# State-space block of a fused layer stack: another order and split of the scan preparation

## Chip, cores and metric

The kernel runs on one core of a Trainium2 chip. The metric is the device time of one execution in microseconds, as the median of several runs; the profile is of one further execution. Engines are named as in the profile: PE is TensorE, PEld its weight loads, DVE VectorE, ACT ScalarE, POOL GpSimd.

## What is computed

The program is a stack: a deformable convolution, a bidirectional gated scan, a two-directional selective state-space block, a mixture of experts, a conformer-like block with attention, and a second mixture of experts. The change lies in the state-space block and in one line of the normalisations that all the later blocks use. Cut to that block (length 256, 4 sequences, so 1024 positions; width 64, inner width 128, 16 states, rank 16 for dt):

```python
def _mamba(x, in_proj_w, conv_w, conv_b, x_proj_w, dt_proj_w, dt_proj_b, A_log, Dvec, out_proj_w):
    xs, z = jnp.split(x @ in_proj_w.T, 2, axis=-1)
    xs = silu(causal_conv(xs, conv_w) + conv_b)
    dbc = xs @ x_proj_w.T
    dt = jax.nn.softplus(dbc[..., :DT_RANK] @ dt_proj_w.T + dt_proj_b)
    Bm, Cm = dbc[..., DT_RANK:DT_RANK + D_STATE], dbc[..., DT_RANK + D_STATE:]
    dA = jnp.exp(dt[..., None] * -jnp.exp(A_log))
    dBu = dt[..., None] * Bm[:, :, None, :] * xs[..., None]
    _, hs = jax.lax.associative_scan(combine, (dA, dBu), axis=1)   # h = dA * h + dBu
    y = jnp.einsum('blds,bls->bld', hs, Cm) + xs * Dvec
    return (y * jax.nn.silu(z)) @ out_proj_w.T

y_fwd = _mamba(xn, *fp)                          # xn: x after two layer normalisations
y_bwd = jnp.flip(_mamba(jnp.flip(xn, 1), *bp), 1)
out = y_fwd + y_bwd + xn_first
```

## The kernel before

The kernel is written engine by engine: each block of code is one engine's queue, worked off in the order in which it stands, and every hand-over is a semaphore that one engine raises and another waits for. So the order around the change is set by hand. Everything lies in SBUF from the start (eight loads); tiles are 128 partitions by 1024 positions, and four PSUM tensors of two banks each, PA to PD (psum_a to psum_d in the profile), are shared by all stages. `room` and `room2` are two large SBUF areas that the tiles of a stage are cut from.

The state-space block runs in this order. Direction 0 is the forward one, 1 the backward one; n numbers states, 0 to 15 for direction 0 and 16 to 31 for direction 1.

- Normalisation of x2 in two halves of four tiles: VectorE takes moments (L742, L745), GpSimd forms the root with `rstd` (L242 to L249; in the merged form two variants at once, 8 columns), VectorE normalises (L762), TensorE transposes (L1237), ScalarE and VectorE write m_in (L465, L776), the first into rows 0 to 63, the second, shifted by one position, into rows 64 to 127. GpSimd then computes the residual m_res (L263, L264, L321).
- Input projection and convolution as one product with the combined weight m_w (L1249), in half columns for both directions; ScalarE forms half and tanh (L476, L477), VectorE xs (L784).
- The product with x_proj (L1256) gives B, C and the 16 rows of dt's rank. ScalarE copies these rows to m_dtr (L483) and B, C to m_bc in bf16 (L484); TensorE projects dt with the bias as a 17th row (L1262). VectorE takes the remainder of B and C (L789) and GpSimd splits it into further bf16 parts (L328, L329).
- Softplus of both directions: Abs, Exp (L488, L490), three steps on VectorE (L794 to L797), Ln (L493, after a table load). z: product (L1269), tanh (L496, after another table load), m_z (L806).
- dt and dt times xs of direction 0 on VectorE (L801, L803), of direction 1 on GpSimd (L342, L344).
- Per state: TensorE spreads row n of B over PSUM (L1281, PA or PD in turn) and of C (L1289, PC); VectorE multiplies by dtx (`drive`, L815) and scans (`scan`, L823); ScalarE copies C (L505) and takes the exponential of dt (L508); GpSimd multiplies the state by C (`weigh`, L352); TensorE sums these products in PB (`gather`, L1296). A scan waits for the product of two states before, which reads its buffer (semaphore m_hc, raised by 4 at the start and by 1 with each product). After state 16, and at the end, `output` (L836, L839) adds D and multiplies by m_z.

## Time and profile before

| | us |
|---|---|
| median of 3 runs | 526.09 |
| lowest, highest | 525.41, 526.39 |
| the profiled execution | 527.04 |
| its span, first to last instruction | 525.3 |
| PE busy | 388.0 (74%) |
| DVE busy | 342.2 (65%) |
| POOL busy | 199.5 (38%) |
| ACT busy | 167.5 (32%) |
| mean granted clock of TensorE | 0.782 of full speed |

In the chain that ended last PE has 26% of the span and DVE 21%; the rest is spread over many short pieces. Busy shares are means over stages with different limits, so they say little on one stage. The granted clock is given as a share of 2.4 GHz: 0.50 is 1.2 GHz. A product of f32 tiles with 512 columns stands in the trace as two records.

### The profile page before, as it was taken

The page shows a single profiled execution, that of the slowest core. Times are in us where ns is not written, and L with a number is a line of the kernel's source. Part 1 is how long each engine was busy: PE and PEld are TensorE (multiplying, and loading weights), DVE is VectorE, ACT ScalarE, POOL GpSimd, SP SyncE. Part 2 cuts the span into 40 slices and gives each one's busy share as a digit, 9 for nine tenths or more (in the row PEclk, how much of TensorE's full clock was granted, in tenths as well). Part 3 has the DMA queues.
Part 4 walks back from the last instruction along what each step waited for, and adds up shares of the span by engine and source line. Part 5 has one row for each costly group of instructions (what it writes and reads, how often), then busy time and mean ns, then how long its engine had stood idle before and what let it go on. Part 6 is the DMA issues. An engine that isn't in the chain of part 4 may idle for free.

```text
span 525.3 us, 4976 instructions
## 1 busy us (share of the span) xinstructions
PE 388.0 (74%) x1590; PEld 206.0 (39%) x1590; DVE 342.2 (65%) x702; ACT 167.5 (32%) x251; POOL 199.5 (38%) x166
## 2 busy tenths in 40 slices
PE   3989974479387876878767996468798393856994
PEld 1358851233032332323245442154555172344442
DVE  3174535356899999999854269565456788574356
ACT  2266422038655555356301001211443100501000
POOL 4085940315366666466626002531344402230000
PEclk9979995577569999799975998555569577555998
DMA  8400000000000000000000000000000000000000
GB/s 350 181 1 1 2 2 0 0 0 2 0 0 0 0 0 0 0 0 0 0 2 0 0 1 0 1 0 0 2 0 2 0 1 1 0 0 1 0 1 20
DMA packets 1460, 7.50 MB, mean 14 GB/s; under 512 B 288, under 2 KB 672, under 8 KB 928
## 3 DMA queue, kind: packets, MB, share of 16 engines
q1 hardware_dynamic: 1440, 7.24, 3.5%
q8 instruction: 11, 0.18, 0.1%
q14 instruction: 9, 0.07, 0.0%
HBM read 6.98 MB, written 0.26 MB: 14 GB/s over the span
## 4 chain that ended last, share of the span: by engine, by line
PE 26%; DVE 21%; issue 7%; POOL 4%; ACT 2%; DVEq 0%; POOLq 0%; PEldq 0%
PE psum_a L1392 3%; PE psum_b L1392 3%; POOL ln_r L249 2%; DVE room L1055 2%; PE psum_d L1424 2%; DVE ln_out L762 2%; DVE ln_stats L742 2%; PE psum_a L1339 2%; DVE ln_aff L932 1%; PE psum_c L1470 1%; DVE psum_a L815 1%; DVE psum_d L815 1%; PE psum_d L1359 1%; PE psum_d L1408 1%; PE psum_c L1408 1%
## 5 line engine op out<-in xcount | busy, mean ns | idle before, releaser
L352 POOL TENSOR_TENSOR room<-room 128x1024 f32<-128x1024 f32 x32 | 75.4, 2355 | 45.7 <-DVE room L823 40.2
L1296 PE MATMUL psum_b<-room,pack_g 128*128 128x512 f32 x128 | 63.3, 620 | 5.8 <-POOL room L352 3.1
L242 POOL TENSOR_SCALAR ln_ve<-ln_mv 128x4 f32<-128x4 f32 x24 | 6.2, 259 | 146.5 <-DVE ln_mv L745 146.4
L505 ACT ACTIVATE room<-psum_c 128x1024 f32<-128x1024 f32 x32 | 32.7, 1023 | 54.8 <-PE psum_c L1289 54.7
L1339 PE MATMUL psum_a<-pack_g,ln_out 128*64 128x128 f32 (+1 forms) x48 | 13.7, 428 | 38.6 <-DVE ln_out L762 38.6
L823 DVE TENSOR_TENSOR_SCAN room<-room,psum_a 128x1024 f32<-128x1024 f32 x16 | 36.6, 2287 | 4.0 <-DVE psum_a L815 2.7
L823 DVE TENSOR_TENSOR_SCAN room<-room,psum_d 128x1024 f32<-128x1024 f32 x16 | 36.6, 2287 | 3.0 <-DVE psum_d L815 2.9
L1296 PEld LDWEIGHTS psum_b<-room,pack_g 128*128 128x128 f32 x128 | 25.2, 199 | 29.4 <-issue 16.9
L508 ACT ACTIVATE room<-room,m_a 128x1020 f32<-128x1020 f32 x32 | 36.4, 1136 | 0.0
L281 POOL TENSOR_TENSOR room<-room 128x768 f32<-128x768 f32 x8 | 22.6, 2838 | 20.7 <-ACT room L420 14.2
L249 POOL TENSOR_TENSOR ln_r<-ln_ve,pack_g 128x4 f32<-128x4 f32 (+1 forms) x24 | 27.8, 1159 | 2.0
L1339 PEld LDWEIGHTS psum_a<-pack_g,ln_out 128*64 128x64 f32 (+1 forms) x48 | 7.0, 148 | 47.7 <-DVE ln_out L762 33.6
L383 POOL TENSOR_TENSOR room<-room,c_r 128x1024 f32<-128x1024 f32 x8 | 15.1, 1893 | 27.6 <-DVE c_r L1020 27.6
L1281 PE MATMUL psum_a<-m_bc,pack_low 128*128 128x512 bf16 x32 | 10.9, 427 | 18.5 <-DVE room L823 13.5
L652 DVE TENSOR_TENSOR room<-room 128x1536 f32<-128x1536 f32 x8 | 19.9, 2530 | 6.4 <-PE psum_b L1163 4.3
L1289 PE MATMUL psum_c<-m_bc,pack_low 128*128 128x512 bf16 x64 | 21.3, 418 | 1.5 <-DVE room L806 1.2
L396 ACT ACTIVATE room<-psum_a,pack_gc 64x512 f32<-64x512 f32 x8 | 6.2, 774 | 47.2 <-PE psum_a L1339 47.2
L396 ACT ACTIVATE room<-psum_a 128x512 f32<-128x512 f32 (+1 forms) x6 | 3.6, 595 | 54.9 <-PE psum_a L1339 54.9
L1172 PE MATMUL psum_d<-room 128*64 128x128 f32 x288 | 19.9, 279 | 0.0
L815 DVE TENSOR_TENSOR psum_a<-room,psum_a 128x1024 f32<-128x1024 f32 x16 | 19.3, 1209 | 0.8 <-POOL room L342 0.8
L815 DVE TENSOR_TENSOR psum_d<-room,psum_d 128x1024 f32<-128x1024 f32 x16 | 19.3, 1206 | 0.0
L1281 PE MATMUL psum_d<-m_bc,pack_low 128*128 128x512 bf16 x32 | 10.5, 413 | 11.8 <-DVE room L823 11.8
(326 smaller groups left out, 837.0 us busy)
## 6 DMA issues: line engine op xcount, KB each, us to landing
pack_gc<-in_gc SPq DMA_DIRECT2D x1, 1593.0 KB, 13.7
pack_gm<-in_gm SPq DMA_DIRECT2D x1, 1196.0 KB, 10.3
pack_gm<-in_gm SPq DMA_DIRECT2D x1, 1192.0 KB, 16.0
pack_g<-in_g SPq DMA_DIRECT2D x1, 1113.5 KB, 6.0
pack_g<-in_g SPq DMA_DIRECT2D x1, 851.0 KB, 8.0
pack_gx<-in_gx SPq DMA_DIRECT2D x1, 640.5 KB, 3.6
out<-room SPq DMA_DIRECT2D x2, 128.0 KB, 2.4
pack_low<-in_low SPq DMA_DIRECT2D x1, 224.0 KB, 7.9
```

What stands on the lines that cost most here:

```text
L249: pool.tensor_tensor(out, root, cst("power").unsqueeze(2).to_broadcast(shape), ALU.pow).then_inc(sem("ln_r"), 1)
L281: pool.tensor_tensor(samp[:, t % 4, 6:9], hy, hx, ALU.mult).then_inc(sem("samp_pool"), 1)
L352: pool.tensor_tensor(m_hc[:, k % 2], m_h[:, k % 2], m_cs[k], ALU.mult).then_inc(sem("m_hc"), 1)
L505: act.activation(m_cs[k], PC[:, :], ACT.Copy).then_inc(sem("m_cs"), 1)
L508: act.activation(m_da[:, d, k % 2].rearrange("p (b l) -> p b l", l=HW)[:, :, lo:hi], m_dt[:, d].rearrange("p (b l) -> p b l", l=HW)[:, :, ...
L815: dve.tensor_tensor((PA, PD)[slot][:, :], m_dtx[:, d], (PA, PD)[slot][:, :], ALU.mult)\
L823: dve.tensor_tensor_scan(m_h[:, slot, order], m_da[:, d, slot, order], (PA, PD)[slot][:, order], 0.0, ALU.mult, ALU.add).then_inc(sem("m_h ...
L1281: last = pe.matmul((PA, PD)[slot][:, h * 512:(h + 1) * 512], pick[:, bass.ds(s, 1)].to_broadcast([P, P]), m_bc[:, d, h * 512:(h + 1) * 512 ...
L1289: last = pe.matmul(PC[:, h * 512:(h + 1) * 512], pick[:, bass.ds(s + DS, 1)].to_broadcast([P, P]), m_bc[:, d, h * 512:(h + 1) * 512], star ...
L1296: last = pe.matmul(PB[:, h * 512:(h + 1) * 512], ident, m_hc[:, slot, h * 512:(h + 1) * 512], start=first, stop=last_one, skip_group_check ...
L1339: last = pe.transpose(PA[0:cols, t * P:(t + 1) * P], src(t), ident)
L1392: last = pe.matmul((PA, PB)[f][:, columns(h)], cst(f"e_w1{m}")[:, j * F + f * P:j * F + (f + 1) * P], e_x[:, j, columns(h)], start=False, ...
```

## The change

- dt is no longer projected in two steps. A combined weight m_wc (x_proj's dt rows times dt_proj, one small product per direction, copied by ScalarE) multiplies xs directly (`dt_raw`); the bias is a one-row product into the same bank ahead of it (`dt_bias`). m_dtr and its copies go.
- Direction 0's convolution, dt and softplus come first. The softplus is written in another form: Ln gets its 1 + exp as a bias, and the correction (m_one) and the positive part (m_pos) are formed apart. The half of xs moves from ScalarE to VectorE.
- The z products alternate between the directions; direction 1 reads the shifted copy in rows 64 to 127 and has its weight there. The table for Ln and Exp is loaded once, behind z's tanh, and the scan's exponentials use it too.
- Direction 1's B, C and dt products come behind z. Its Abs, Relu, Exp and Ln stand on ScalarE between the exponentials of the first states; its remaining steps, and m_res with the plain root that only m_res needs (`plain_root`), stand on GpSimd in 14 pieces, one behind each product of states 0 to 13 (`beside`). VectorE waits for direction 1's dt and dtx ahead of state 16.
- GpSimd now raises m_hc by 4 behind both splits of B and C and direction 0's dt.
- `rstd` in the merged form computes only the variant that VectorE waits for (4 columns); in the first pair of the attention block the other one, for c_n, follows as `plain_root`.
- Table loads of ScalarE are written out by hand, four as before.

Longer runs of removed lines, and a few helpers like `shape` and `exps` that only wrap lines shown above, are left out:

```diff
-        m_exp, m_one, m_log = part(6 * N, 2, N), part(8 * N, 2, N), part(10 * N, 2, N)
+        m_exp = [part(i * N, N) for i in (6, 12)]
+        m_one = [part(i * N, N) for i in (8, 5)]
+        m_log = [part(i * N, N) for i in (10, 4)]
+        m_pos = [part(i * N, N) for i in (9, 13)]
...
+                i, out = (1, 2) if merged else (0, second)
+                scale, shift = (1.0 + EPS, EPS * EPS) if merged else (1.0, EPS)
+                then(pool.tensor_scalar(ln_ve[:, i, half(h)], ln_mv[:, second, half(h), 1], scale, shift, ALU.mult, ALU.add))
+                power(ln_r[:, out:out + 1, half(h)], ln_ve[:, i:i + 1, half(h)], HALF).then_inc(sem("ln_r"), 1)
...
+            def plain_root():
+                pool.wait_ge(sem("ln_r"), norms[0])
+                then(pool.tensor_scalar(ln_ve[:, 0], ln_mv[:, 0, :, 1], EPS, None, ALU.add))
+                then(power(ln_r[:, 0:1], ln_ve[:, 0:1], T))
...
+            def split(d):
                 pool.wait_ge(sem("m_rest"), d + 1)
-                if d == 1:
+                if d == 0:
+                    pool.wait_ge(sem("m_da_edge"), 2)
+                else:
                     pool.wait_ge(sem("m_bc"), 1)
                 then(pool.tensor_copy(m_bc[64:128, d], m_rest[64:128, d]))
                 pool.tensor_tensor(m_bc[96:128, d], m_rest[96:128, d], m_bc[96:128, d], ALU.subtract)\
                     .then_inc(sem("m_bc"), 1)
-            pool.wait_ge(sem("m_dtx"), 1)
-            pool.wait_ge(sem("m_bc"), 2)
+            pool.wait_ge(sem("m_xs"), 4)
             for d in range(2):
                 edge = 0 if d == 0 else HW - 1
                 pool.memset(m_da[:, d].rearrange("p s (b l) -> p (s b) l", l=HW)[:, :, edge:edge + 1], 0.0)\
                     .then_inc(sem("m_da_edge"), 1)
-
-            pool.wait_ge(sem("m_log"), 2)
-            pool.wait_ge(sem("m_da_edge"), 2)
+            for d in range(2):
+                split(d)
+            pool.wait_ge(sem("m_bc"), 2)
+            pool.wait_ge(sem("m_dt"), 1)
             pool.sem_inc(sem("m_hc"), 4)
...
+            def beside(n):
+                h, t = columns(n % 2), m_dt[:, 1, columns(n % 2)]
+                if n < 2:
+                    pool.wait_ge(sem("m_exp"), 2)
+                    pool.wait_ge(sem("m_bc"), 2)
+                    pool.tensor_scalar(m_one[1][:, h], m_exp[1][:, h], 1.0, 1.0, ALU.add, ALU.subtract).then_inc(sem("m_late"), 1)
+                elif n < 4:
+                    pool.wait_ge(sem("m_pos"), 2)
+                    pool.tensor_tensor(t, m_pos[1][:, h], m_exp[1][:, h], ALU.add).then_inc(sem("m_late"), 1)
+                elif n < 6:
+                    pool.wait_ge(sem("m_late"), n - 1)
+                    pool.tensor_tensor(t, t, m_one[1][:, h], ALU.subtract).then_inc(sem("m_late"), 1)
+                elif n < 8:
+                    pool.wait_ge(sem("m_log"), 2)
+                    pool.wait_ge(sem("m_late"), n - 1)
+                    pool.tensor_tensor(t, t, m_log[1][:, h], ALU.add).then_inc(sem("m_late"), 1)
+                    if n == 7:
+                        pool.wait_ge(sem("m_late"), 8)
+                        pool.sem_inc(sem("m_dt"), 1)
+                elif n < 10:
+                    pool.tensor_tensor(m_dtx[:, 1, h], t, m_xs[:, 1, h], ALU.mult).then_inc(sem("m_late"), 1)
+                    if n == 9:
+                        pool.wait_ge(sem("m_late"), 10)
+                        pool.sem_inc(sem("m_dtx"), 1)
+                elif n == 10:
+                    plain_root()
+                elif n == 11:
+                    then(pool.tensor_tensor(m_res[:], x2[:], every_c(ln_mv[:, 0, :, 0]), ALU.subtract))
+                elif n == 12:
+                    then(pool.tensor_tensor(m_res[:], m_res[:], every_c(ln_r[:, 0]), ALU.mult))
+                elif n == 13:
+                    pool.tensor_tensor(m_res[:], m_res[:], x2[:], ALU.add).then_inc(sem("m_res"), 1)
+            for n in range(DS):
+                weigh(n, n % 4)
+                beside(n)
...
-            pair(merged=True)
...
+            def decayed(d):
+                act.wait_ge(sem("m_dt_psum"), d + 1)
+                if d == 1:
+                    act.wait_ge(sem("m_z"), 2)
+                act.activation(m_exp[d], dt_bank[d][:, :], ACT.Abs).then_inc(sem("m_abs"), 1)
+                if d == 1:
+                    act.activation(m_pos[1], dt_bank[d][:, :], ACT.Relu).then_inc(sem("m_pos"), 1)
+                act.wait_ge(sem("m_abs"), d + 1)
+                act.activation(m_exp[d], m_exp[d], ACT.Exp, scale=-1.0).then_inc(sem("m_exp"), 1)
+            def logarithm(d):
+                act.wait_ge(sem("m_exp"), d + 1)
+                if d == 1:
+                    act.wait_ge(sem("m_bc"), 1)
+                act.activation(m_log[d], m_exp[d], ACT.Ln, bias=1.0).then_inc(sem("m_log"), 1)
+            def both(d):
                 act.wait_ge(sem("m_x_psum"), d + 1)
-                act.activation(m_dtr[32:32 + DTR, d], (PB, PC)[d][32:32 + DTR, :], ACT.Copy).then_inc(sem("m_dtr"), 1)
                 act.activation(m_bc[:, d], (PB, PC)[d][:, :], ACT.Copy).then_inc(sem("m_bc_first"), 1)
...
+            for n in range(3):
+                shape(n)
+            decayed(0)
+            shape(3)
+            both(0)
             for d in range(2):
                 act.wait_ge(sem("m_z_psum"), d + 1)
...
+                act.activation(m_z_tanh[:, d], (PA, PD)[d][:, :], ACT.Tanh, scale=0.5).then_inc(sem("m_tanh"), 1)
+            act.preload_act_table_set("natural_log_exp_and_others")
+            logarithm(0)
+            both(1)
...
+            act.wait_ge(sem("m_dt"), 1)
+            exps(0, 0, 0)
+            decayed(1)
+            act.wait_ge(sem("m_c_psum"), 1)
+            act.wait_ge(sem("m_hc"), 1)
+            act.activation(m_cs[0], PC[:, :], ACT.Copy).then_inc(sem("m_cs"), 1)
+            decay(1, 0, 1)
+            logarithm(1)
+            for k in range(2, 4):
+                decay(k, 0, k)
+            with act.Fori(1, DS // 4) as i:
...
+            for n in range(3):
+                shaped(n)
+            dve.wait_ge(sem("m_exp"), 1)
+            step(dve.tensor_scalar(m_one[0], m_exp[0], 1.0, 1.0, ALU.add, ALU.subtract))
+            shaped(3)
+            dve.scalar_tensor_tensor(m_pos[0], PD[:, :], 0.0, m_exp[0], ALU.max, ALU.add).then_inc(sem("m_pos"), 1)
+            rest(0)
+            settle()
+            dve.wait_ge(sem("m_pos"), 1)
+            then(dve.tensor_tensor(m_pos[0], m_pos[0], m_one[0], ALU.subtract))
             for d in range(2):
...
+                dve.wait_ge(sem("m_tanh"), 4 + d + 1)
+                dve.scalar_tensor_tensor(m_z[:, d], m_z_tanh[:, d], 1.0, (PA, PD)[d][:, :], ALU.add, ALU.mult).then_inc(sem("m_z"), 1)
             dve.wait_ge(sem("m_log"), 1)
-            dve.tensor_tensor(m_dt[:, 0], m_log[:, 0], m_exp[:, 0], ALU.add).then_inc(sem("m_dt"), 1)
+            dve.tensor_tensor(m_dt[:, 0], m_log[0], m_pos[0], ALU.add).then_inc(sem("m_dt"), 1)
             dve.wait_ge(sem("m_dt"), 1)
             dve.tensor_tensor(m_dtx[:, 0], m_dt[:, 0], m_xs[:, 0], ALU.mult).then_inc(sem("m_dtx"), 1)
-            for d in range(2):
-                dve.wait_ge(sem("m_tanh"), 4 + d + 1)
-                dve.scalar_tensor_tensor(m_z[:, d], m_z_tanh[:, d], 1.0, (PB, PC)[d][:, :], ALU.add, ALU.mult).then_inc(sem("m_z"), 1)
+            rest(1)
...
+            pe.wait_ge(sem("loaded_g1"), 16)
+            for d in range(2):
+                last = pe.matmul(PC[:, d * DI:(d + 1) * DI], cst(f"m_w_xr{d}", 0, DTR), cst(f"m_w_dt{d}", 0, DTR),
+                                 start=True, stop=True)
+            last.then_inc(sem("m_wc_psum"), 1)
+            pe.wait_ge(sem("cleared"), 4)
+            def dt_bias(d):
+                for h in range(2):
+                    pe.matmul((PD, PB)[d][:, columns(h)], cst(f"m_w_dt{d}", 32, 33), m_row, start=True, stop=False)
+            dt_bias(0)
...
+            def dt_raw(d):
+                for h in range(2):
+                    pe.wait_ge(sem("m_xs"), 2 * d + h + 1)
+                    last = pe.matmul((PD, PB)[d][:, columns(h)], m_wc[:, d], m_xs[:, d, columns(h)], start=False, stop=True)
+                last.then_inc(sem("m_dt_psum"), 1)
+            def both(d):
+                for h in range(2):
+                    pe.wait_ge(sem("m_xs"), 2 * d + h + 1)
+                    last = pe.matmul((PB, PC)[d][:, columns(h)], cst(f"m_w_x{d}"), m_xs[:, d, columns(h)], start=True, stop=True)
+                last.then_inc(sem("m_x_psum"), 1)
+            for n in range(3):
+                convolved(n)
+            dt_raw(0)
+            convolved(3)
+            both(0)
+            pe.wait_ge(sem("m_abs"), 1)
+            pe.wait_ge(sem("m_pos"), 1)
+            for h in range(2):
                 for d in range(2):
...
+                    last = pe.matmul((PA, PD)[d][:, columns(h)], cst("m_w_z", C * d, C * d + C),
+                                     m_in[C * d:C * d + C, 2 * h:2 * h + 2, 3 - d:3 - d + HW], start=True, stop=True)
+                    if h == 1:
+                        last.then_inc(sem("m_z_psum"), 1)
+            both(1)
+            pe.wait_ge(sem("m_bc_first"), 1)
+            pe.wait_ge(sem("m_rest"), 1)
+            dt_bias(1)
+            dt_raw(1)
...
                 if first:
-                    pe.wait_ge(sem("m_z"), 2)
+                    pe.wait_ge(sem("m_bc_first"), 2)
+                    pe.wait_ge(sem("m_rest"), 2)
```

ScalarE in the scan preparation, from the first B and C copy to the second z tanh. Before:

```order
L484 ACTIVATE m_bc<-psum_b 128x1024
L483 ACTIVATE room<-psum_c 16x1024
L484 ACTIVATE m_bc<-psum_c 128x1024
L488 ACTIVATE room<-psum_d 128x1024
L490 ACTIVATE room<-room 128x1024
L488 ACTIVATE room<-psum_a 128x1024
L490 ACTIVATE room<-room 128x1024
L493 ACT_TABLE_LOAD
L493 ACTIVATE room<-room 128x1024 x2
L496 ACT_TABLE_LOAD
L496 ACTIVATE room<-psum_b 128x1024
L496 ACTIVATE room<-psum_c 128x1024
```

Now, from the first Abs (L531) on; L535 is Exp, L541 Ln, L554 z's tanh, L565 a state's exponential, L533 Relu:

```order
L531 ACTIVATE room<-psum_d 128x1024
L535 ACTIVATE room<-room 128x1024
L524 ACTIVATE room<-psum_c,m_cb_half 128x512
L545 ACTIVATE m_bc<-psum_b 128x1024
L554 ACTIVATE room<-psum_a 128x1024
L554 ACTIVATE room<-psum_d 128x1024
L555 ACT_TABLE_LOAD
L541 ACTIVATE room<-room 128x1024
L545 ACTIVATE m_bc<-psum_c 128x1024
L565 ACTIVATE room<-room,m_a 128x4x255
L531 ACTIVATE room<-psum_b 128x1024
L533 ACTIVATE room<-psum_b 128x1024
```

Direction 1's Abs, Relu and Exp have moved behind the first state's exponential, and one table load stands between z's tanh and Ln.

TensorE from the convolution on, before (L1249 convolution, L1256 B, C and dt rows, L1262 dt, L1269 z, L1281 first spread):

```order
L1249 MATMUL psum_b<-m_in,m_w 128x512 x2
L1249 MATMUL psum_c<-m_in,m_w 128x512 x2
L1249 MATMUL psum_b<-m_in,m_w 128x512 x2
L1249 MATMUL psum_c<-m_in,m_w 128x512 x2
L1256 MATMUL psum_b<-room,pack_g 128x512 x2
L1256 MATMUL psum_c<-room,pack_g 128x512 x2
L1262 MATMUL psum_d<-room,pack_g 128x512 x2
L1262 MATMUL psum_a<-room,pack_g 128x512 x2
L1269 MATMUL psum_b<-m_in,pack_g 128x512 x2
L1269 MATMUL psum_c<-m_in,pack_g 128x512 x2
L1281 MATMUL psum_a<-m_bc,pack_low 128x512 x2
```

Now (L1348 convolution, L1355 dt, L1361 B and C, L1373 z, L1327 bias, L1393 first spread):

```order
L1348 MATMUL psum_c<-m_in,m_w 128x512 x2
L1355 MATMUL psum_d<-room 128x512 x2
L1348 MATMUL psum_c<-m_in,m_w 128x512 x2
L1361 MATMUL psum_b<-room,pack_g 128x512 x2
L1373 MATMUL psum_a<-m_in,pack_g 128x512
L1373 MATMUL psum_d<-m_in,pack_g 128x512
L1373 MATMUL psum_a<-m_in,pack_g 128x512
L1373 MATMUL psum_d<-m_in,pack_g 128x512
L1361 MATMUL psum_c<-room,pack_g 128x512 x2
L1327 MATMUL psum_b<-room,pack_g 128x512 x2
L1355 MATMUL psum_b<-room 128x512 x2
L1393 MATMUL psum_a<-m_bc,pack_low 128x512 x2
```

Direction 0's dt product stands in the middle of the convolution, z alternates between two banks, and direction 1's products stand between z and the first spread.

GpSimd around the first state, before (L328, L329 split, L336 edges of the decay, L342, L344 direction 1's dt and dtx; the products follow in a loop):

```order
L328 CAST m_bc<-room 64x1024
L329 TENSOR_TENSOR m_bc<-room,m_bc 32x1024
L328 CAST m_bc<-room 64x1024
L329 TENSOR_TENSOR m_bc<-room,m_bc 32x1024
L336 MEMSET room 128x8 x2
L342 TENSOR_TENSOR room<-room 128x1024
L344 TENSOR_TENSOR room<-room 128x1024
```

Now (L356 product, L364 and L367 pieces of direction 1's softplus):

```order
L344 MEMSET room 128x8 x2
L337 CAST m_bc<-room 64x1024
L338 TENSOR_TENSOR m_bc<-room,m_bc 32x1024
L337 CAST m_bc<-room 64x1024
L338 TENSOR_TENSOR m_bc<-room,m_bc 32x1024
L356 TENSOR_TENSOR room<-room 128x1024
L364 TENSOR_SCALAR room<-room 128x512
L356 TENSOR_TENSOR room<-room 128x1024
L364 TENSOR_SCALAR room<-room 128x512
L356 TENSOR_TENSOR room<-room 128x1024
L367 TENSOR_TENSOR room<-room 128x512
```

Ahead of the scan only the splits and the edges are left; one piece follows each product.

## Rows read from the trace of the kernel before

**Rows 1.** Windows: start:end, length, busy time and count of each engine, granted clock.

```profile
98.20:142.70 44.50, 29.43 (x56) 10.80 (x56) 27.79 (x46) 23.31 (x27) 19.68 (x17) 0.65 0.00 1
110.00:112.00 2.00, 2.00 (x4) 0.76 (x3) 0.00 (x0) 0.00 (x0) 0.00 (x0) 0.50 0.00 0
114.00:116.00 2.00, 2.00 (x6) 0.81 (x5) 0.96 (x2) 1.30 (x3) 0.00 (x0) 1.00 0.00 0
```

**Rows 2.** Timeline, first normalisation: start, busy us, engine, line, operation, tiles, count.

```profile
99.74 0.20 POOL L244 TENSOR_SCALAR ln_ve<-ln_mv 128x4 f32<-128x4 f32 x1
...
100.02 1.67 POOL L249 TENSOR_TENSOR ln_r<-ln_ve,pack_g 128x8 f32<-128x8 f32 x1
101.73 1.11 DVE L762 TENSOR_SCALAR ln_out<-x,ln_mv,ln_r 128x128 f32<-128x128 f32 x4 [1.55 <-POOL ln_r L249]
...
104.17 3.89 DVE L762 TENSOR_SCALAR ln_out<-x,ln_mv,ln_r 128x128 f32<-128x128 f32 x4 [1.33 <-POOL ln_r L249]
104.21 1.05 POOL L263 TENSOR_TENSOR m_res<-x,ln_mv 128x512 f32<-128x512 f32 x1
```

**Rows 3.** Lines by form, GpSimd: busy us, mean ns of one, idle before.

```profile
L249 POOL TENSOR_TENSOR ln_r<-ln_ve,pack_g 128x4 f32<-128x4 f32 x20 | 21.1, 1057 | 1.7
...
L271 POOL TENSOR_SCALAR room<-pack_gx,gn_grp,gn_rstd 128x256 f32<-128x256 f32 x4 | 5.0, 1265 | 6.2 <-DVE gn_shift L622 6.2
```

**Rows 4.** Timeline, TensorE: the first convolution, at low and at high clock.

```profile
109.22 3.46 PE L1249 MATMUL psum_b<-m_in,m_w 128*128 128x512 f32 x4 [0.62 <-DVE m_in L776]
...
112.51 1.88 PE L1249 MATMUL psum_c<-m_in,m_w 128*128 128x512 f32 x4
```

**Rows 5.** Timeline, TensorE: an earlier stage, matmuls on rows 0-63 and 64-127.

```profile
21.99 0.69 PE L1136 MATMUL psum_c<-pack_g,room 64*128 64x512 f32 x1
22.01 0.69 PE L1136 MATMUL psum_d<-pack_g,room 64*128 64x512 f32 x1
```

**Rows 6.** Timeline, ScalarE, in the scan preparation.

```profile
113.36 0.68 ACT L477 ACTIVATE room<-psum_b,m_cb_half 128x512 f32<-128x512 f32 x1
...
124.32 1.02 ACT L488 ACTIVATE room<-psum_d 128x1024 f32<-128x1024 f32 x1
...
128.44 1.28 ACT L493 ACT_TABLE_LOAD   x1
...
129.74 1.06 ACT L493 ACTIVATE room<-room 128x1024 f32<-128x1024 f32 x1
```

**Rows 7.** Timeline, GpSimd and VectorE, in the scan preparation.

```profile
123.73 1.03 POOL L328 CAST m_bc<-room 64x1024 bf16<-64x1024 f32 x1 [16.01 <-DVE room L789]
...
124.85 2.13 POOL L329 TENSOR_TENSOR m_bc<-room,m_bc 32x1024 bf16<-32x1024 f32 x1
...
128.57 2.98 POOL L329 TENSOR_TENSOR m_bc<-room,m_bc 32x1024 bf16<-32x1024 f32 x1
...
129.60 1.22 DVE L797 SCALAR_TENSOR_TENSOR room<-psum_d,room 128x1024 f32<-128x1024 f32 x1
```

**Rows 8.** Single lines, VectorE: duration ns min/median/max, first to last start, form.

```profile
L815 DVE TENSOR_TENSOR psum_d<-room,psum_d x16: 1206/1206/1208, 144.9 to 257.3; 128x1024 f32<-128x1024 f32 x16
...
L823 DVE TENSOR_TENSOR_SCAN room<-room,psum_a x16: 2286/2287/2289, 142.7 to 255.1; 128x1024 f32<-128x1024 f32 x16
...
L839 DVE SCALAR_TENSOR_TENSOR room<-room x4: 691/691/2445, 206.7 to 267.7; 128x512 f32<-128x512 f32 x4
```

**Rows 9.** The page, costliest groups: busy us, mean ns, idle before.

```profile
L352 POOL TENSOR_TENSOR room<-room 128x1024 f32<-128x1024 f32 x32 | 75.4, 2355 | 45.7 <-DVE room L823 40.2
...
L508 ACT ACTIVATE room<-room,m_a 128x1020 f32<-128x1020 f32 x32 | 36.4, 1136 | 0.0
...
L1289 PE MATMUL psum_c<-m_bc,pack_low 128*128 128x512 bf16 x64 | 21.3, 418 | 1.5 <-DVE room L806 1.2
```

**Rows 10.** Timeline, first normalisation pair of the attention block.

```profile
334.46 2.54 DVE L762 TENSOR_SCALAR ln_out<-ln_aff,ln_mv,ln_r 128x64 f32<-128x64 f32 x4 [1.47 <-POOL ln_r L249]
...
329.36 1.66 POOL L249 TENSOR_TENSOR ln_r<-ln_ve,pack_g 128x8 f32<-128x8 f32 x1
```

182 lines of the change are left out of this document (78 added, 104 removed).

## Prediction

> **What bounds the kernel now.** I read the windows first, to find which stage the change lies in; then the timeline of that stage, engine by engine, to find what waits for what; then single lines for the price of each piece. From 98.2 to 142.7 us, between the second residual sum and the first scan of the state-space block, no engine is busy for as much as two thirds of the time (TensorE 29.4 of 44.5 us, VectorE 27.8, ScalarE 23.3, GpSimd 19.7 [rows 1]). That stretch is one long chain of dependences, so what counts is the length of the chain, not the work. Behind it stand 32 states at about 3.6 us. There VectorE is the pace: a drive of 1.21 and a scan of 2.29 [rows 8], with GpSimd's product of 2.36 beside them [rows 9]. So GpSimd has about 1.1 to 1.2 us to spare in each state. The change shortens the chain and puts work into that spare time.
>
> **The chain up to the first convolution.** GpSimd roots the variances: two tensor_scalars and a power over 8 columns, 1.67 [rows 2]; with 4 columns it takes 1.06 [rows 3]. The change drops one tensor_scalar (0.20 and a gap of 0.08) and halves the columns, so each half is ready about 0.9 earlier. The second normalise group of VectorE takes 3.89 where the first, of the same four instructions, takes 1.11; beside the slow one GpSimd runs the m_res products, from 104.21 [rows 2]. These move into the scan, and I take 1.11 for the second group too. New times: power of half 0 at 99.74 to 100.79, first group to 101.94; half 1 rooted at 102.33, second group 102.37 to 103.48 instead of 104.17 to 108.06. That is 4.6 earlier, so the first convolution starts at 104.65 instead of 109.22 [rows 4]. TensorE's new work ahead of it (two small products for the combined weight, a bias row into psum_d) falls into time in which it waits for ln_out. ScalarE's copy of the weight is covered as well: it waits for nothing but those products.
>
> **From the convolution to the first scan.** Before, this took from 109.22 to 142.7 [rows 4, 8], 33.5 us, since both directions had to be finished: GpSimd multiplied direction 1's dt and dtx ahead of the first scan. Now only direction 0 is finished, but the chain also holds z and the split of direction 1's B and C. Counted from the start of the convolution:
> - First convolution at the low clock 3.46, the second at the high clock, start to start 1.72 (from its 1.88 [rows 4]): 5.2. Before, the granted clock was 0.50 until 112 and 1.00 at 114 [rows 1], that is 1.2 and then 2.4 GHz, after TensorE had run back to back from 109.2; I expect the same pattern.
> - tanh 0.68 [rows 6], then half and product on VectorE, 0.69 each [rows 8] with hand-overs of about 0.05: 7.4.
> - The second dt product, about 1.1: 8.5. Abs from PSUM 1.02, Exp 1.06 [rows 6] (that of Ln): 10.75.
> - The fourth tanh 0.68, its half and product 1.46: 12.9. The positive part from PSUM, 1.22 [rows 7]: 14.15. It stands in front of z, whose bank it reads.
> - z: four matmuls, eight records. Directions 0 and 1 now use rows 0 to 63 and 64 to 127. The trace has such a pair, into different banks, at 21.99 and 22.01, side by side [rows 5]; so I count four records' time instead of eight: 1.9 at the high clock, 3.5 at the low one [rows 4]. TensorE has idled some 2.2 us by then, so either level can hold. Middle 2.7: 17.0.
> - Two tanh 1.02 and 0.92, hand-over 0.1: 19.05. Table load 1.28, Ln 1.06 [rows 6]: 21.4.
> - VectorE: dt, dtx, and the remainder of direction 1, each like 1.22 [rows 7]: 25.2.
> - GpSimd splits that remainder, 1.03 and 2.13 [rows 7], and only then releases the first scan, as its m_hc increment stands behind both splits: 28.7.
>
> So the first scan starts at about 104.65 + 28.7 = 133.4 instead of 142.7: **9.3 us earlier**. Bounds: 0.8 less or more by the clock at z; 0.85 less if the split takes 2.98 as beside VectorE's SBUF work [rows 7]: 7.6 to 10.1.
>
> On ScalarE the table load now stands between z's tanh and Ln, in the chain. The trace shows the load begin when the Exp ahead of it ends, and Ln 0.02 after it [rows 6]. The Trainium skill (ScalarE: Activation LUTs, What ACT_TABLE_LOAD costs) adds a drain of 1380 ns to the 1283 ns; by it the sum would be 1.4 longer, and the rows here do not bear that out.
>
> **The first states.** Direction 1's softplus now stands in ScalarE's queue. The second scan needs the second exponential, and behind the release of VectorE (25.2 on the list) ScalarE works off the first exponential 1.14 [rows 9], Abs, Relu and Exp of direction 1 (about 2.95), a copy 0.95, then waits for a C spread of two matmuls at 0.42 [rows 9], another copy 0.95 and the second exponential 1.14. That ends about 8.4 later, 33.6; VectorE could start at 28.7 + 3.6 = 32.3. **Loss 1.3** (bounds 0.9 and 2.0). Direction 1's Ln follows and just fits ahead of the third.
>
> **GpSimd beside the scan.** In states 0 to 13 GpSimd gets 14 extra pieces. Ten are half steps of 512 columns: eight two-input products, 1.05 [rows 2] to 1.18 (half of 2.36 [rows 9]), here 1.25 with the gap, 10.0; and two tensor_scalars, whose price no row shows. The nearest is 1.27 for 256 columns [rows 3], which gives 2.5 as an upper bound; half of the cast's 1.03 for 1024 columns [rows 7], 0.5, is a lower one. I take 1.5 each, 3.0. The plain root takes 2.1 (a tensor_scalar and a power of 8 columns, 1.67 [rows 2], with gaps), the three m_res products 3.4. Sum 18.5. Room: 14 times 3.6 less 2.44 is 16.2, plus 2.3 that a product may lag before the scan two states on waits for it, plus the 1.3 just lost: 19.8. So it fits on the whole; I put **0.4** for single states (bounds 0 and 2.5). 
>
> **After the scan.** In the first normalisation pair of the attention block the power over 8 columns, 1.66, stands alone in VectorE's way, and the last normalise takes 2.54 beside GpSimd's products [rows 10]. The first becomes 1.05 and loses a tensor_scalar of about 0.3 with its gap (-0.9); the second gets the plain root between itself and the products and should take about 1.05 (-1.5). **2.4 us** (bounds 0.9 and 2.5). The table load behind the scan falls into ScalarE's idle time.
>
> **The sum.** -9.3 + 1.3 + 0.4 - 2.4 = -10.0 us. The profiled execution took 527.04 (span 525.3, 1.74 around it), 0.95 more than the median of 526.09: it would become 517.0, and the median **516.1**. The bounds add up to -11.7 (514.4) and -4.0 (522.1).
>
> **The rivals.**
> - *GpSimd becomes the pace of direction 0.* For it: 18.5 against 19.8 us leaves little, and the tensor_scalars have no price. At 2.5 each, and 1.35 for a product, the sum is 22.3, 2.5 over the room. Against it: a product that moves half the elements needs about half of 2.36. Time 518.6.
> - *TensorE stays at the low clock through the rest of the preparation.* For it: the mean granted clock of the whole stretch is only 0.65 [rows 1], and the bias rows use a single row of the array. Then z, the second B and C product, the bias and the dt product take 3.46 each and end at 118.9 + 13.8 = 132.7. The spread for state 0 stands behind them on TensorE, and Abs, Relu and Exp of direction 1 wait for them on ScalarE, so the first scan would start near 135.0 and the second 1.6 later than forecast. Against it: between 109.2 and 114 the same kind of work, back to back, ended at 1.00 [rows 1]. Time 517.7.
> - *Slower: GpSimd's extra pieces block the scan itself.* One VectorE operation between SBUF tiles took 2.45 instead of 0.69 beside GpSimd's product [rows 8]. If drive or scan stood still like that during each extra piece, direction 0 would lose up to 14 times 1.2 = 16.8: time 532.9. It becomes slower than before from 10.0 / 14 = 0.71 per state on. Against it: the scan takes 2286 to 2289 ns in all 16 executions of a slot [rows 8] although GpSimd works beside it for two thirds of the time; its second operand lies in PSUM.
> - *The shorter chain does not come out:* the first scan stays near 142 for a wait that I have not seen. The first scan follows the split and the drive directly, so I see no place for it.
>
> **How the numbers follow.** Forecast 0.66, GpSimd as the pace 0.14, low clock 0.11, blocked scan 0.05, chain unchanged 0.04. The first three are faster: 0.91. Of the fourth and fifth I put 0.06 on slower and 0.03 on no change; 0.2%, about 1 us, is what a measurement can tell from no change. Range: from 514.0 (514.4 and the scatter of the runs) to 521.5, which takes in the first two rivals and most of both together.
>
> **What would show it.** Right: the second normalise group near 1.1; first convolution near 104.7; z's two directions in parallel; first scan near 133.4; second scan some 4.9 behind it, then 3.6 per state; GpSimd's products starting later and later behind their scans in states 2 to 13, without VectorE waiting for them. Wrong: VectorE idle ahead of scans with GpSimd as releaser (first rival), 0.50 from 119 to 133 (second), scans above 2.29 (third), or a first scan released by something other than the split.

## The result, and the profile after

The changed kernel takes 512.73 us in the median (510.32 to 513.12, 4 runs) where the kernel before took 525.75 in the same comparison: a ratio of 0.9749, 95% interval 0.9723 to 0.9774. In a second comparison it took 513.05 against 526.38, ratio 0.9771 (0.9744 to 0.9797). That is 13.0 and 13.3 us less. Forecast were 10.0 less, 516.1 us, with a range from 514.0: the direction was right, the gain was larger than the range allowed.

The profiled execution has a span of 510.9 against 525.3, 14.4 less. The starts of a few instructions that both kernels have cut the two spans into stretches; they add up to the spans:

| stretch (us) | before | after | difference | forecast |
|---|---|---|---|---|
| start to the second residual sum | 97.53 | 97.34 | -0.19 | 0 |
| A: residual sum to first convolution | 11.69 | 6.91 | -4.78 | -4.6 |
| B: first convolution to first scan | 33.51 | 28.26 | -5.25 | -4.8 |
| C: first to second scan | 3.60 | 4.39 | +0.79 | +1.3 |
| D: second to last scan | 112.36 | 112.36 | 0.00 | +0.4 |
| E: last scan to attention's bias product | 60.30 | 60.24 | -0.06 | 0 |
| F: bias product to first scores | 49.12 | 46.45 | -2.67 | -2.4 |
| G: first scores to output projection | 33.10 | 30.86 | -2.24 | 0 |
| output projection to the end | 124.09 | 124.09 | 0.00 | 0 |

Every forecast step is there, each a little better than forecast, and one gain is there that no step named: G, where no instruction was changed.

**Stretch A.** The timeline of the changed kernel, GpSimd and VectorE (columns as in [rows 2]):

```profile
99.52 1.04 POOL L251 TENSOR_TENSOR ln_r<-ln_ve,pack_g 128x4 f32<-128x4 f32 x1
...
100.60 1.12 DVE L840 TENSOR_SCALAR ln_out<-x,ln_mv,ln_r 128x128 f32<-128x128 f32 x4 [0.61 <-POOL ln_r L251]
100.93 1.01 POOL L251 TENSOR_TENSOR ln_r<-ln_ve,pack_g 128x4 f32<-128x4 f32 x1
...
101.98 1.11 DVE L840 TENSOR_SCALAR ln_out<-x,ln_mv,ln_r 128x128 f32<-128x128 f32 x4 [0.26 <-POOL ln_r L251]
```

The power over 4 columns takes 1.04 and 1.01, and the second normalise group 1.11 where it took 3.89 [rows 2].

**Stretch B.** TensorE, in the timeline and in windows (the columns of [rows 1]), then ScalarE and VectorE up to the first scans:

```profile
104.25 5.79 PE L1348 MATMUL psum_b<-m_in,m_w 128*128 128x512 f32 x8 [0.63 <-DVE m_in L854]
...
119.53 0.59 PE L1373 MATMUL psum_a<-m_in,pack_g 64*128 64x512 f32 x1
119.57 0.59 PE L1373 MATMUL psum_d<-m_in,pack_g 64*128 64x512 f32 x1
```

```profile
104.00:106.00 2.00, 1.75 (x2) 0.84 (x3) 0.84 (x2) 0.44 (x1) 0.00 (x0) 0.50 0.00 0
110.00:112.00 2.00, 2.00 (x6) 0.83 (x5) 1.46 (x3) 0.89 (x2) 0.00 (x0) 1.00 0.03 8
119.00:121.00 2.00, 1.97 (x9) 0.82 (x9) 1.97 (x2) 0.00 (x0) 0.79 (x1) 1.00 0.00 0
```

```profile
121.94 1.02 ACT L554 ACTIVATE room<-psum_d 128x1024 f32<-128x1024 f32 x1
122.97 1.28 ACT L555 ACT_TABLE_LOAD   x1
124.27 1.06 ACT L541 ACTIVATE room<-room 128x1024 f32<-128x1024 f32 x1
...
129.13 1.23 DVE L898 TENSOR_TENSOR psum_a<-room,psum_a 128x1024 f32<-128x1024 f32 x1
132.51 2.29 DVE L906 TENSOR_TENSOR_SCAN room<-room,psum_a 128x1024 f32<-128x1024 f32 x1 [2.15 <-POOLq L350]
...
136.90 2.29 DVE L906 TENSOR_TENSOR_SCAN room<-room,psum_d 128x1024 f32<-128x1024 f32 x1 [0.98 <-ACT room L565]
...
140.50 2.29 DVE L906 TENSOR_TENSOR_SCAN room<-room,psum_a 128x1024 f32<-128x1024 f32 x1 [0.19 <-DVE psum_a L898]
```

z's two directions run in pairs 0.04 apart, much as the pair of [rows 5] did, and at the granted clock of 1.00, which is 2.4 GHz: eight records in 1.99. The table load begins 0.01 behind the tanh and Ln 0.02 behind the load; the drain of 1380 ns that the Trainium skill (ScalarE: Activation LUTs, What ACT_TABLE_LOAD costs) adds is not seen here. The first scan waits 2.15 for the release behind GpSimd's second split (L350), the second 0.98 for its exponential (L565), and from the third on there are 3.6 per state.

**Stretch D.** Single lines of the changed kernel (the columns of [rows 8]), first the scans, then GpSimd's new pieces:

```profile
L906 DVE TENSOR_TENSOR_SCAN room<-room,psum_a x16: 2286/2287/2289, 132.5 to 245.7; 128x1024 f32<-128x1024 f32 x16
...
L364 POOL TENSOR_SCALAR room<-room x2: 1927/1939/1951, 137.2 to 141.6; 128x512 f32<-128x512 f32 x2
...
L367 POOL TENSOR_TENSOR room<-room x2: 1272/1276/1279, 146.2 to 149.7; 128x512 f32<-128x512 f32 x2
```

The scans are as fast as before [rows 8] and wait for no product of GpSimd. The tensor_scalar of 512 columns takes 1.94 (taken: 1.5), the product 1.28 (taken: 1.25 with its gap).
**Stretches F and G.** TensorE and VectorE in the attention block, and TensorE's clock there, after:

```profile
309.50 0.69 PE L1550 MATMUL psum_b<-pack_gc 24*128 24x256 f32 x2
...
323.92 0.98 DVE L840 TENSOR_SCALAR ln_out<-ln_aff,ln_mv,ln_r 128x64 f32<-128x64 f32 x4 [1.41 <-POOL ln_r L251]
...
355.95 0.80 PE L1576 MATMUL psum_a<-room 32*128 32x256 f32 x2
...
386.81 1.10 PE L1612 MATMUL psum_a<-pack_gc,room 128*128 128x64 f32 x8
```

```profile
367.00:371.00 4.00, 4.00 (x20) 2.15 (x16) 2.54 (x4) 2.65 (x12) 1.90 (x1) 0.50 0.00 0
371.00:373.00 2.00, 2.00 (x16) 1.43 (x15) 0.72 (x2) 0.15 (x2) 1.56 (x1) 0.91 0.00 0
```

and the same two moments of the kernel before:

```profile
384.00:388.00 4.00, 4.00 (x20) 2.58 (x18) 1.85 (x2) 1.25 (x5) 1.48 (x1) 0.50 0.00 0
388.00:390.00 2.00, 2.00 (x14) 0.89 (x10) 0.77 (x2) 1.06 (x5) 1.03 (x1) 0.82 0.00 0
```

The normalise group that took 2.54 [rows 10] takes 0.98. And the clock rises from 1.2 to 2.4 GHz 15.4 us behind the first scores (at 355.95), where before it rose 20.6 behind them (at 368.11). In both kernels TensorE stands still for 3.4 behind the second scores, and from there to the rise it is busy without a break at half speed.

### The profile page after: what moved, and what is told of

It is laid out like the page before. It is cut to its first block, busy times and chain, and to the rows that moved or that the text cites. A ratio compares the mean times of both kernels' runs of the same rounds, so it can differ in the third digit from the quotient of the medians.

```text
span 510.9 us, 4977 instructions
## 1 busy us (share of the span) xinstructions
PE 385.3 (75%) x1598; PEld 206.8 (40%) x1602; DVE 334.6 (65%) x703; ACT 164.3 (32%) x247; POOL 206.6 (40%) x174
## 4 chain that ended last, share of the span: by engine, by line
PE 26%; DVE 22%; issue 7%; POOL 3%; ACT 3%; DVEq 0%; POOLq 0%; PEldq 0%
PE psum_a L1510 3%; PE psum_b L1510 3%; DVE room L1139 2%; POOL ln_r L251 2%; PE psum_d L1542 2%; DVE ln_stats L820 2%; PE psum_a L1457 2%; DVE ln_aff L1016 2%; DVE ln_out L840 1%; ACT room L642 1%; DVE psum_a L898 1%; DVE psum_d L898 1%; PE psum_d L1477 1%; PE psum_d L1526 1%; PE psum_c L1526 1%
## 5 line engine op out<-in xcount | busy, mean ns | idle before, releaser
L356 POOL TENSOR_TENSOR room<-room 128x1024 f32<-128x1024 f32 x32 | 75.4, 2359 | 27.5 <-DVE room L906 26.3
L565 ACT ACTIVATE room<-room,m_a 128x1020 f32<-128x1020 f32 x32 | 36.4, 1137 | 0.5 <-DVEq L892 0.5
L251 POOL TENSOR_TENSOR ln_r<-ln_ve,pack_g 128x4 f32<-128x4 f32 (+1 forms) x26 | 28.7, 1103 | 2.2
L427 POOL TENSOR_TENSOR room<-room,c_r 128x1024 f32<-128x1024 f32 x8 | 15.2, 1894 | 25.5 <-DVE c_r L1104 25.5
L1393 PE MATMUL psum_d<-m_bc,pack_low 128*128 128x512 bf16 x32 | 10.1, 398 | 13.5 <-DVE room L906 13.5
L1256 PE MATMUL psum_d<-room 128*64 128x128 f32 x288 | 19.9, 279 | 0.0
L1393 PE MATMUL psum_a<-m_bc,pack_low 128*128 128x512 bf16 x30 | 9.6, 398 | 12.9 <-DVE room L906 11.4
## 6 DMA issues: line engine op xcount, KB each, us to landing
pack_gm<-in_gm SPq DMA_DIRECT2D x1, 1196.0 KB, 10.2
```

The lines of the kernel that those rows point to most:

```text
L251: return pool.tensor_tensor(out, root, cst("power").unsqueeze(2).to_broadcast([P, 1, n]), ALU.pow)
L356: pool.tensor_tensor(m_hc[:, k % 2], m_h[:, k % 2], m_cs[k], ALU.mult).then_inc(sem("m_hc"), 1)
L565: act.activation(m_da[:, d, k % 2].rearrange("p (b l) -> p b l", l=HW)[:, :, lo:hi], m_dt[:, d].rearrange("p (b l) -> p b l", l=HW)[:, :, ...
```

## Experiments

The stretches of every profile, with the medians of the timed runs and the median of the kernel before in the same comparison ("-" where only the profiled execution was run). Bold is what the edit should have moved.

| kernel | time (before) | A | B | C | F | G |
|---|---|---|---|---|---|---|
| before | 525.75 | 11.69 | 33.51 | 3.60 | 49.12 | 33.10 |
| before_again | - | 11.68 | 34.64 | 3.60 | 49.11 | 32.84 |
| changed | 512.73 (525.75) | 6.91 | 28.26 | 4.39 | 46.45 | 30.86 |
| changed_again | 513.05 (526.38) | 6.92 | 27.76 | 4.39 | 46.45 | 31.31 |
| ln_undone | 518.35 (526.14) | **11.70** | 30.30 | 3.96 | 46.44 | 31.17 |
| wide_root | 517.98 (526.14) | **8.91** | 30.30 | 4.38 | 46.43 | 31.30 |
| pair_wide | 513.81 (526.14) | 6.90 | 27.52 | 4.38 | **48.91** | 30.11 |
| pair_wide_again | 517.02 (526.76) | 6.91 | 27.87 | 4.39 | **48.94** | 30.33 |
| z_one_by_one | - | 6.90 | **27.65** | 4.39 | 46.42 | 32.68 |
| early_release | 508.00 (526.38) | 6.90 | **25.86** | **3.60** | 46.44 | 31.19 |
| four_more_pieces | 515.92 (526.38) | 6.90 | 28.26 | 4.38 | 46.43 | 31.30 |
| busy_before_scores | 511.19 (526.38) | 6.90 | 27.84 | 4.39 | 46.44 | **29.63** |
| before_busy | 523.52 (525.39) | 11.68 | 33.43 | 3.60 | 49.12 | **29.64** |
| early_release_busy | 507.68 (525.39) | 6.90 | 27.98 | 3.60 | 46.43 | **29.77** |
| before_short_norm | 520.36 (525.39) | **6.91** | 34.00 | 3.61 | 49.12 | 32.78 |
| before_short_pair | 522.82 (526.76) | 11.70 | 33.44 | 3.61 | **46.67** | 31.23 |
| before_both_norms | 516.28 (526.76) | **6.90** | 33.98 | 3.60 | **46.63** | 30.96 |
| shift_1 / 2 / 3 | 511.77 / 515.21 / 518.20 (525.38) | 6.91 | 28.21 / 28.26 / 27.67 | 4.39 | 46.43 | 31.17 / 31.10 / 30.93 |

A and F repeat to a few hundredths. B and G don't: the clock's rises fall at another point of the work in each execution.

E is not in the table, as no edit touches it, but it scatters more than G. It takes 58.3 to 58.8 in thirteen of the twenty profiles, 60.2 to 60.3 in five and 61.9 in two, and it goes by TensorE's mean granted clock in that stretch: 0.88, 0.83 and 0.81. One and the same kernel can have either end, pair_wide and pair_wide_again (windows):

```profile
249.43:308.13 58.70, 49.16 (x164) 25.66 (x164) 31.40 (x83) 3.24 (x6) 16.90 (x24) 0.88 0.00 0
248.43:310.35 61.92, 52.51 (x165) 28.58 (x165) 31.46 (x83) 3.24 (x6) 16.94 (x24) 0.81 0.00 0
```

So two medians can differ by 2 to 3 us without the edit having done it, and a time is best read beside the stretches.

**The normalisation ahead of the scan, put back whole and in part.**

```diff
 for h in range(2):
-    rstd(0, h, True)
+    rstd(0, h, True, wide=True)              # both roots, 8 columns
+normed(m_res[:], x2[:])                      # ln_undone alone
+pool.tensor_tensor(m_res, m_res, x2, ALU.add)
```

Beside the scan the plain root falls away in both kernels, and in ln_undone the three m_res products too.

> The changed kernel with the normalisation ahead of the scan as it was before: both roots in one power over 8 columns for each half, and the three m_res products ahead of the split. Theory A (each piece has its own price on the chain): the second normalise group of VectorE takes about 3.9 again instead of 1.11, the first convolution starts near 109.0 instead of 104.25, all behind it moves by the same 4.8, and the time goes from 512.7 to 517.5. Theory B (the early start is partly lost again on the way, since other work ahead of the scan sets its start): the first convolution is 4.8 later but the first scan, now at 132.5, moves by less than 3, and the time stays under 516.

> The changed kernel with the power over 8 columns and its second tensor_scalar put back ahead of the scan, but with the m_res products left beside the scan (the plain root there falls away). Theory A (GpSimd's products slowed the second normalise group): the group stays at 1.1, only the power's 0.6 and the tensor_scalar's 0.3 come back for each half, so the first convolution starts near 105.9 instead of 104.25 and the time is 514.4. Theory B (the wide power, not the products, made the group slow): the group takes 3.9 and the time is that of the kernel with both put back, about 517.5.

VectorE's second group with both put back, and both groups with the wide power alone:

```profile
103.17 3.89 DVE L842 TENSOR_SCALAR ln_out<-x,ln_mv,ln_r 128x128 f32<-128x128 f32 x4 [1.34 <-POOL ln_r L249]
```

```profile
101.53 1.11 DVE L845 TENSOR_SCALAR ln_out<-x,ln_mv,ln_r 128x128 f32<-128x128 f32 x4 [1.55 <-POOL ln_r L249]
103.98 1.11 DVE L845 TENSOR_SCALAR ln_out<-x,ln_mv,ln_r 128x128 f32<-128x128 f32 x4 [1.33 <-POOL ln_r L249]
```

So GpSimd's products, not the power, made the group slow: 2.8 of A's 4.8 are theirs, 2.0 belong to the power with its second tensor_scalar. ln_undone came out 0.9 above its expected 517.5, wide_root 3.6 above its 514.4, with runs from 514.21 to 520.59, of which the profiled one took 515.80; what the three at 520 did is not shown. In both profiles the next stretch, B, grew by 2.0 as well, and TensorE's timeline shows why (wide_root, z):

```profile
122.26 1.06 PE L1378 MATMUL psum_a<-m_in,pack_g 64*128 64x512 f32 x1
122.33 1.05 PE L1378 MATMUL psum_d<-m_in,pack_g 64*128 64x512 f32 x1
...
123.11 1.06 PE L1378 MATMUL psum_a<-m_in,pack_g 64*128 64x512 f32 x1
```

z's pairs stand 0.85 apart instead of 0.43: the clock fell to 1.2 GHz behind TensorE's pause of 2.1, as it had not in the changed kernel, and the first convolutions had waited longer for its rise. That is the second rival of the prediction, in part, in a kernel in which only the start of the chain had moved.

**z in another order.** The loops over `d` and `h` change places.

> The changed kernel with the order of the z products changed only: direction 0's two halves, then direction 1's, instead of the directions in turn. Theory A (the two directions ran side by side because they stand in different rows of the array and different banks): pairs of records no longer start within 0.04, the eight take some 3.4 instead of 1.9, direction 0's tanh starts as before, direction 1's about 0.7 later, and the first scan 0.7 later. Theory B (the records overlapped for another reason): no difference in the records, and none at the scan.

TensorE's timeline:

```profile
118.32 0.59 PE L1373 MATMUL psum_a<-m_in,pack_g 64*128 64x512 f32 x1
118.36 0.59 PE L1373 MATMUL psum_d<-m_in,pack_g 64*128 64x512 f32 x1
118.75 0.59 PE L1373 MATMUL psum_a<-m_in,pack_g 64*128 64x512 f32 x1
```

Theory A fell: direction 1's records (psum_d) still run 0.04 behind direction 0's (psum_a), although direction 0's second half now stands ahead of them in the queue. On different rows of the array the records don't follow the order of the program.

**Four more pieces on GpSimd.**

```diff
 weigh(n, n % 4)
 beside(n)
+if n in (2, 3, 4, 5):
+    then(pool.tensor_tensor(m_res[:], x2[:], every_c(ln_mv[:, 0, :, 0]), ALU.subtract))
```

> The changed kernel with four more products of 512 columns on GpSimd, one in each of states 2 to 5 (the m_res difference, worked out four times ahead of its place). In the changed kernel the tightest wait is 0.44 (state 13's scan after the product of state 11). Theory A (GpSimd's room was as good as used up, as the sum of 18.5 against 19.8 had it): four pieces of 1.27 are 5.1, less 0.44 of room, so 4.6 longer, 517.3, with VectorE idle behind GpSimd's products up to state 13. Theory B (there was more room than counted): the same time, 512.7.

VectorE's waits in direction 0 (line, releaser, us in total, times, longest):

```profile
DVE room L908 <- POOL room L356: 5.6, 8, 1.3
DVE room L908 <- POOLq L350: 2.1, 1, 2.1
DVE room L908 <- ACT room L567: 1.0, 1, 1.0
```

Now the scans wait for GpSimd's products, and D grows from 112.36 to 116.42. A piece took 1.05 and a gap of 0.08: four are 4.5, less the room of 0.44 in the changed kernel, which is the 4.06 seen. By the median the time rose by 2.9 only, where 4.6 were expected; in the two profiles E is 1.5 shorter with the pieces than in the changed kernel's first. The first rival was thus one half microsecond away.

**An earlier release.**

```diff
-for d in range(2):
-    split(d)
+split(0)
 pool.wait_ge(sem("m_dt"), 1)
 pool.sem_inc(sem("m_hc"), 4)
+split(1)
...
 exps(0, 0, 0)
+exps(1, 0, 1)
 decayed(1)
```

The root and the m_res products stand beside states 16 to 19.

> The changed kernel with the release of the first scan put between the two splits of GpSimd, the second state's exponential right behind the first on ScalarE, and the root and the m_res products moved from states 10 to 13 to the first four states of direction 1. Theory A (the split alone held the first scan back, and GpSimd has the room): the first scan starts 2.15 sooner, at its drive's end, the second 3.6 behind it instead of 4.4, together 2.9, so 509.8. Theory B (GpSimd, back to back already in states 2 to 13, becomes the pace): scans wait for its products somewhere in states 2 to 10, by 1 to 2 in sum, 511 to 512.

VectorE's timeline:

```profile
129.64 2.29 DVE L908 TENSOR_TENSOR_SCAN room<-room,psum_a 128x1024 f32<-128x1024 f32 x1 [0.21 <-DVE psum_a L900]
...
133.24 2.29 DVE L908 TENSOR_TENSOR_SCAN room<-room,psum_d 128x1024 f32<-128x1024 f32 x1 [0.19 <-DVE psum_d L900]
...
137.15 2.29 DVE L908 TENSOR_TENSOR_SCAN room<-room,psum_a 128x1024 f32<-128x1024 f32 x1 [0.50 <-ACT room L566]
```

Both waits are gone, 0.3 comes back at the third scan, and no scan waits for GpSimd. The time is 508.0 (ratio to the kernel before 0.9672, 0.9641 to 0.9703): faster than both kernels, by 5.0 than the changed one in the same comparison, where 2.9 were expected. Against the first profile of the changed kernel B and C hold 3.2 of the 5.0 and E, which the edit does not touch, 1.7.

**TensorE kept busy in its pause.** Four unused matmuls of 512 columns between the second scores and the first turned probabilities, in the changed kernel, in the one before, and with the early release (there two more ahead of z):

```diff
+if u == 1:
+    for k in range(4):
+        pe.matmul(PC[:, 0:512], ident, cst("e_w10")[:, 0:512], start=True, stop=True)
 if 2 <= u < 2 * B + 2:
     turn_probs(u - 2)
```

> The changed kernel with four more products of 512 columns on TensorE (their result is not used) between the second scores and the first turned probabilities of the attention block, where it idles 3.4 now. Theory A (the clock comes up after TensorE has worked without a pause, and the pause sets it back): the granted clock reaches 1.00 some 5 sooner within the stage, the stretch from the first scores to the output projection falls from 30.9 to 28 or less, and the time to about 510. Theory B (the rise does not hang on what TensorE does there): no change, or up to 0.5 longer as the products delay the third scores.

> The kernel before with the same four products of 512 columns on TensorE between the second scores and the first turned probabilities (their result is not used). Theory A (the rise hangs on TensorE's own work in that stage and on nothing in the change): it falls by about as much as the changed kernel did with them, 1.5 to 1.9, to 524.5, and the stretch from the first scores to the output projection to about 29.6 as there. Theory B (in the kernel before something else keeps the clock low): that stretch stays over 32.

> The kernel with the early release (release between the splits, second exponential ahead, root and m_res products in direction 1), and with unused products of 512 columns on TensorE in two of its pauses: the four between the second scores and the first turned probabilities, and two ahead of z. Theory A (both gains stand side by side): 508.0 less 1.9 is 506.1, z's records start 0.43 apart, and from the first convolution to the first scan 25.2 to 25.9. Theory B (the clock's rise is spent elsewhere): 507.5 to 508.5.

Windows of busy_before_scores, whose first scores start at 356.75:

```profile
356.00:360.00 4.00, 4.00 (x22) 2.50 (x22) 1.80 (x2) 0.00 (x0) 0.00 (x0) 0.52 0.00 0
360.00:362.00 2.00, 2.00 (x7) 0.81 (x6) 0.11 (x1) 1.85 (x8) 0.00 (x0) 1.00 0.00 0
```

With the pause filled, the clock is up 3.1 behind the first scores (3.5 in before_busy), and G is 29.63 and 29.64, the same in both kernels; 28 or less had been expected for the first. So G hangs on TensorE's clock, and the point of the rise on what TensorE does just before. The time fell by 1.9 in each of the two, although G had been some 2 longer in the kernel before. Beside the early release the expected 506.1 was not reached: G was 29.77, but B was 27.98 in the profile instead of 25.2 to 25.9, as the clock's rise came late in the first convolutions (6.2 behind their start, 3.4 in early_release), and 507.68 is not told apart from 508.00.

**The kernel before, again and with single parts of the change.** before_short_norm takes over the part ahead of the scan, before_short_pair that in the attention block, before_both_norms both:

```diff
-rstd(0, h, True); normed(m_res[:], x2[:])    # before_short_norm: 4 columns, m_res beside states 10 to 13
+rstd(0, h, True, first=True)
...
-pair(merged=True)                            # before_short_pair
+for h in range(2):
+    rstd(0, h, True, first=True)
+    rstd(1, h)
+plain_root()
```

> The kernel before once more, unaltered, for a second look at the stretches by which the two kernels are compared. Theory A (the clock's rise falls at another point in each execution of this kernel too): 11.7 from the second residual sum to the first convolution and 49.1 from the attention block's bias product to its first scores, as in the first profile, since TensorE waits there for others; but not again 33.1 from the first scores to the output projection and 60.3 from the last scan to the bias product. Theory B (the kernel before always has its rise late): 33.1 and 60.3 again within 0.2.

> The kernel before with one part of the change alone: ahead of the scan the power over 4 columns with one tensor_scalar, and the plain root and the three m_res products beside states 10 to 13. The attention block's pair and the preparation itself are as before. Theory A (each part brings its own price): the first convolution is 4.8 earlier, 6.9 behind the second residual sum, the first scan is earlier by the same, and the time falls from 526.3 to 521.5. Theory B (the part's gain is partly taken up by something else that holds the first scan): the first scan is less than 3 earlier, and the time over 523.

> The kernel before with only the first normalisation pair of the attention block changed (power over 4 columns, the plain root behind it). Theory A (the earlier rise of the clock comes with the pair, which brings the first scores 2.7 nearer to what TensorE did before): from the bias product to the first scores 46.4 instead of 49.1, from there to the output projection about 31.2 instead of 33.0, and the time 2.7 and 1.8 below the kernel before, 521.2 where that has 525.7. Theory B (the rise comes with the preparation or by chance): 46.4 and 33.0, time 523.0.

> The kernel before with both normalisations changed, ahead of the scan and in the attention block, but with its own preparation: all of the change but the dt projection, z and direction 1's softplus. Theory A (rise with the pair): 4.8, 2.7 and 1.8 below the kernel before, 516.4 where that has 525.7; the preparation is worth the rest to the changed kernel's 512.9, 3.5. Theory B (rise with the preparation or by chance): 518.2, and the preparation is worth 5.3, which is what the stretch from the first convolution to the second scan shows (33.9 + 3.6 before, 27.9 + 4.4 after).

before_again has its rise late a second time, G 32.84; only E (58.4 instead of 60.3) and B moved. The short normalisation gives the kernel before 5.0 (ratio 0.9906, 0.9889 to 0.9923), A's 4.8. The short pair gives it 3.9 (ratio 0.9918, 0.9905 to 0.9932), not the 2.5 of F alone: G falls from 33 to 31.23 with it. Windows of before_short_pair, whose first scores start at 365.31:

```profile
379.00:381.00 2.00, 2.00 (x10) 0.84 (x8) 1.20 (x2) 1.50 (x8) 0.60 (x2) 0.50 0.00 0
381.00:383.00 2.00, 2.00 (x16) 1.46 (x14) 0.82 (x1) 0.00 (x0) 1.69 (x1) 0.88 0.00 0
```

The rise is 16 behind the scores, as in the changed kernel. So in the kernel before, the unforeseen gain came with the pair: G is 32.8 to 33.1 in the three profiles with the old pair and 31.0 and 31.2 in the two with the new one. Five profiles don't rule out chance. Both parts together give 10.5, which leaves 2.5 to 2.8 of the time for the preparation; its stretches B and C are 4.9 shorter in the changed kernel's profile than in that of before_both_norms, but E is 1.9 longer there.

**The changed kernel with the old pair, twice, and with its attention block shifted.** pair_wide puts the wide power back there alone. The shifts put one, two or three unused additions on VectorE between the directions of the scan:

```diff
 dve.wait_ge(sem("m_dtx"), 2)
+for k in range(1):                           # 2, 3
+    then(dve.tensor_tensor(t3[:], x2[:], x2[:], ALU.add))
 states(DS, 1)
```

> The changed kernel with only the first normalisation pair of the attention block as before (power over 8 columns for each half, no plain root behind it). Theory A: it costs 1.0 ahead of the hidden layer and 1.5 at the second normalise group, together 2.5, so 515.2; where the granted clock comes up in the attention stage does not hang on the pair, and the stretch from the first scores to the end is as long as in some execution of the unchanged kernel. Theory B (the shorter pair also brought the clock up sooner): another 2 or so is lost behind the first scores, 517.3.

> The changed kernel with the old pair in the attention block, a second time. Theory A (rise with the pair): now 32.5 to 33 from the first scores to the output projection, its 30.1 having been chance, and a median 2.7 and 1.8 above the changed kernel's 512.9, 517.4. Theory B: 30 to 31.4 again, and 515.6 by the median.

> The changed kernel with one unused addition of 512 columns (0.69 and a hand-over) on VectorE between the two directions of the scan, where VectorE is the pace: everything behind it begins about 0.75 later, and nothing else is altered. Theory A (where the clock comes up in the attention stage is a matter of when the stage begins): over the three shifts the stretch from the first scores to the output projection takes values from 30 to 33, and reaches 32.5 or more in one profile of the three; the times do not rise by the shifts alone, but by them and up to 2 more or less. Theory B (the change itself brought the clock up sooner): 30.1 to 31.4 in all three, and times of 513.6, 514.4 and 515.1, as the shifts have it.

> The same with two additions, about 1.5 later. Theory A and theory B as for one addition; by B the time is 514.4.

> The same with three additions, about 2.25 later. Theory A and theory B as for one addition; by B the time is 515.1.

With the old pair, F is 2.5 longer again, but G stayed short, 30.11 and 30.33: there the clock rises 14 behind the first scores. The medians are 0.9 and 4.1 above the mean of the changed kernel's two, 512.9; the two profiles differ by 3.2 in E. The shifts turned out larger than meant, since the additions ran beside GpSimd's products (see the end): 1.1, 4.8 and 6.1 between the second and the last scan. G stayed at 31 in all three, so the late rise of the kernel before isn't met just by starting the stage at another time. Against the kernel before in their own comparison the three are 13.6, 10.2 and 7.2 faster, the changed kernel 13.2 in the mean: the times changed by -0.4, +3.0 and +6.0, less than the shifts by 1.5, 1.8 and 0.1. What was expected under theory A of pair_wide_again and of the shifts did not come.

changed_again, the unaltered kernel, had been expected to show the scatter of the clock:

> The changed kernel once more, unaltered. Theory A (the granted clock comes up at another point of the work in each execution, and that is what the time scatters by): from the first convolution to the first scan anything from 27.5 to 30.3, from the first scores to the output projection from 30 to 33 (33.1 in the kernel before, 30.9 in the first profile of the changed one), the run with the higher mean clock the shorter, and a median within 1.5 of 512.7. Theory B (the rise is fixed by the program and came earlier through the change): both stretches within 0.2 of the first profile, 28.3 and 30.9, in this profile too.

It did in B (27.76 after 28.26) and in its runs (511.04 to 515.42), but G was 31.31, not near the 33 of the kernel before; of the kernels with the new preparation and no added matmuls only z_one_by_one had 32.68.

## Why the prediction was off

**The chain up to the first convolution: right.** -4.78 for -4.6, and for the reasons given; wide_root and ln_undone split it into 2.0 and 2.8.

**From the convolution to the first scan: right in mechanism, too small.** The step "28.7 ... 9.3 us earlier" was mis-sized at both ends. On the side of the changed kernel the first two convolutions took 5.8 where 5.2 was counted and z 1.99 where the middle of 2.7 was taken, and the scan came at 28.26. On the other side the 33.51 subtracted from was read from one execution; six profiles with the old preparation have 33.43 to 34.64, 33.8 in the mean, ten with the new one and the new normalisation 27.5 to 28.3, 27.9 in the mean. The step is worth -5.9, not -4.8. The bounds held the clock at z, but not that of the convolutions.

**The first states: right, size off.** +0.79 for +1.3, outside its bounds of 0.9 and 2.0. ScalarE's order was the forecast one, but the second exponential ended at 32.5 of the list instead of 33.6, and VectorE could have started at 31.9 (28.26 and 3.6).

**GpSimd beside the scan: right that it fits, the room counted at the wrong place.** The pieces add up to 2 x 1.94, 8 x 1.28, 1.92 for the root and 3.37 for m_res, 19.4, where 18.5 was forecast. Nothing was lost, for 0.4 forecast. But the tightest wait is not at the end of the pieces: state 13's scan starts at 180.12, 0.44 behind the product of state 11 (177.32 and 2.36), and only the first eleven pieces, 16.0, stand ahead of it. That the sum of all 14 came near the 19.8 says little. The first rival was near, and four more pieces called it up; its own sum was wrong, as eight products at 1.35, two tensor_scalars at 2.5, 2.1 and 3.4 make 21.3, not 22.3, which is 1.5 over the room. The second came only in wide_root and ln_undone, in part; the third had nothing, as scans of 2289 at most show; a first scan that stays put did not happen.

**The attention block: half of it missing.** The step "2.4 us" got its two parts (2.67). But it ended at the first scores, as though everything behind them would only move. Behind them TensorE works at 1.2 GHz until its clock rises, and that point does not move along with the work. It came 4 to 5 nearer to the scores: -2.24 in the profiles compared, 33.0 to 31.2 in before_short_pair. No term and no bound held this, though the trace of the kernel before has the stage at 0.50 up to 388.

**The sum.** With the values of many profiles A, B, C and F give -4.8 - 5.9 + 0.8 - 2.7 = -12.6, and D nothing. So 2.6 of the 3.0 to 3.3 that were missed are terms that were too careful in the same direction, of which B's 1.1 is the largest. G gives some -1.6 to -1.8 more in the profiles; all together are 1 more than the -13.0 and -13.3 of the timed medians. Where that 1 went is not shown; E alone scatters by up to 3.6, and the changed kernel's nine runs lie from 510.3 to 515.4. For the same reason the medians don't single G out: with the pause filled in both kernels, and G equal, they are still 13.3 apart (1.9 and 15.2 below the kernel before). Open remain why the pair moves the clock's rise, and why the old pair does not bring the late rise back in the changed kernel, where it brought it in all three profiles of the kernel before that had it and no added matmuls.

## What to carry to other kernels

A chain of dependences is priced well from single rows, but what stands behind it is not simply moved: where TensorE starts a stage at the low clock, the point of the rise has to be a term with bounds of its own. Read the stretch that is to be subtracted from more than one execution, or give it the scatter of its clock; stretches that no edit touches can scatter by more than the term in question, as E did. Work given to a waiting engine is free until its room is used up, and the wait that then binds is known to tenths from the tightest product; the releases in front of such work are worth a look, since here moving one, and an exponential with it, shortened the stretches B and C by 3.2 of some 510.

## What was not expected of the hardware

A two-operand VectorE operation of 512 columns between SBUF tiles takes 0.69 by itself (the least of [rows 8]'s four). The additions of the shifts, of the same size, took 1.10 for one and 3.89 for two beside GpSimd's products (shift_1 and shift_2):

```profile
189.26 1.10 DVE L929 TENSOR_TENSOR t<-x 128x512 f32<-128x512 f32 x1
```

```profile
189.60 3.89 DVE L929 TENSOR_TENSOR t<-x 128x512 f32<-128x512 f32 x2
```

The normalise group beside m_res slowed in the same way (3.89 for 1.11). The Trainium skill (SBUF — State Buffer, SBUF: two separate sides) has one port pair for VectorE and GpSimd, held for a whole instruction by whichever comes first, and has VectorE need it in its faster modes and for two SBUF inputs; the rows agree, and the scans with one input in PSUM, which never slowed, fit that too.

Matmuls on different rows of the array start side by side even where another stands between them in the queue (z_one_by_one). And the same instructions of the attention block saw the clock rise from 13.8 to 20.6 us behind its first scores, as the kernel around them differed.
